# A fused cross-attention and routed-expert kernel: the slot sums of VectorE placed behind a clip

**Profile.** The page is one execution under the profiler, slowest core; times in us unless marked ns, Lnnn a source line. Parts: engine busy times, 40 slices in busy tenths (PEclk is TensorE's granted clock), DMA queues, the critical chain, the costliest instruction groups (busy, mean ns, idle before and its releaser), DMA issues.

```text
span 1388.2 us, 64656 instructions
## 1 busy us (share of the span) xinstructions
PE 1337.4 (96%) x26480; PEld 1211.9 (87%) x26480; DVE 1141.2 (82%) x2373; ACT 970.0 (70%) x1071; POOL 444.9 (32%) x566
## 2 busy tenths in 40 slices
PE   6999999999999999999999999999999999998596
PEld 5899988999889899898999989999999999997496
DVE  6778888888888888888888888888888888887574
ACT  6677767777777777777777777777777777775364
POOL 5423323323333322333323332222233333221265
PEclk9999999999999999999999999999999999999698
DMA  6343221222222222122222222212222222210132
GB/s 190 114 136 103 70 79 45 72 76 69 79 75 69 79 69 75 42 79 76 69 79 68 77 79 69 75 43 78 77 69 79 74 71 79 69 52 6 49 118 61
DMA packets 72610, 105.47 MB, mean 76 GB/s; under 512 B 7462, under 2 KB 52881, under 8 KB 72562
## 3 DMA queue, kind: packets, MB, share of 16 engines
q1 hardware_dynamic: 68834, 98.19, 23.4%
q0 software_dynamic: 3584, 6.62, 1.5%
q10 hardware_dynamic: 144, 0.00, 0.0%
HBM read 64.10 MB, written 41.60 MB: 76 GB/s over the span
## 4 chain that ended last, share of the span: by engine, by line
PE 85%; DVE 6%; ACT 3%; issue 3%; POOL 2%; DMA 1%; POOLq 0%; ACTq 0%; SPq 0%; DVEq 0%
PE ps L1307 42%; PE ps L1376 21%; PE ps L1397 18%; ACT ex L1209 2%; PE ps L1423 2%; POOL out L692 2%; DVE at_p L774 1%; DVE ex L821 1%; DVE kt_p L782 1%; PE ps L1412 1%; DVE cb L827 1%; DVE kt_p L780 1%; PE ps L1406 1%; PE ps L1319 0%; POOL dest L686 0%
## 5 line engine op out<-in xcount | busy, mean ns | idle before, releaser
L1209 ACT ACTIVATE ex<-ps,m_bias,m_scale 120x1600 f32<-120x1600 f32 (+1 forms) x384 | 648.5, 1689 | 169.2 <-PE ps L1376 164.2
L821 DVE TENSOR_SCALAR ex<-ex 120x1600 f32<-120x1600 f32 (+1 forms) x384 | 389.1, 1013 | 114.6 <-ACT ex L1209 114.6
L1376 PE MATMUL ps<-qbd,kt_p 32*120 32x200 f32 (+1 forms) x9216 | 339.8, 277 | 1.6 <-ACT ex L1209 1.0
L1376 PEld LDWEIGHTS ps<-qbd,kt_p 32*120 32x120 f32 (+1 forms) x9216 | 273.4, 179 | 71.8 <-ACT ex L1209 30.7
L1307 PE MATMUL ps<-wv_p,at_p 128*120 128x256 f32 (+1 forms) x2304 | 321.9, 289 | 1.8 <-DVE kt_p L782 0.3
L1307 PE MATMUL ps<-at_p,wk_p 128*128 128x362 f32 x1536 | 304.0, 340 | 0.0
L1307 PEld LDWEIGHTS ps<-wv_p,at_p 128*120 128x120 f32 (+1 forms) x2304 | 283.7, 182 | 19.6 <-DVE kt_p L782 6.5
L1307 PEld LDWEIGHTS ps<-at_p,wk_p 128*128 128x128 f32 x1536 | 249.3, 189 | 13.0
L645 POOL DMA_INDIRECT rec_d<-rec,slot_u x32 | 46.6, 1455 | 632.6 <-issue 330.5
L1397 PE MATMUL ps<-ex,v_pair 120*17 120x100 f32 x8192 | 199.7, 249 | 0.0
L1397 PEld LDWEIGHTS ps<-ex,v_pair 120*17 120x17 f32 x8192 | 180.0, 98 | 0.6 <-issue 0.4
(11 more groups left out here) (167 smaller groups left out, 1257.8 us busy)
## 6 DMA issues: line engine op xcount, KB each, us to landing
at_raw<-ctx_t SPq DMA_DIRECT2D x128, 361.0 KB, 3.0
rec_d<-zeros SPq DMA_DIRECT2D x32, 1040.0 KB, 5.8
recs<-rec_d SPq DMA_DIRECT2D x32, 130.0 KB, 2.1
x_all<-x SPq DMA_DIRECT2D x5, 640.0 KB, 7.5
x_in<-x SPq DMA_DIRECT2D x32, 100.0 KB
w_gu<-w_ffn SPq DMA_DIRECT2D x8, 352.0 KB, 3.6
rec_d<-rec,slot_u POOLq DMA_INDIRECT x32, 3.2
out<-y_out,dest POOLq DMA_INDIRECT x32, 2.5
```

What stands on the lines that cost most here:

```text
L821: dve.tensor_scalar(e, e, EXP_LO, EXP_HI, ALU.max, ALU.min).then_inc(clipped, 1)
L1209: ac.activation(ex[0:n, u % NE], sps[0:n], ACT.Exp, bias=column(m_bias, n, t, g), scale=column(m_scale, n, t, g)).then_inc(exped, 1)
L1376: last = pe.matmul(sps[0:n, i, m * HR * S:(m + 1) * HR * S], kt_p[rows, x_, c % 2, m, o:o + n], qbd[rows, y, m].rearrange("p h s -> p (h s ...
```

**Timings so far.**

| quantity | value |
|---|---|
| median of 3 | 1389.62 us (1389.24 to 1391.22) |
| profiled execution, its span | 1390.01 us, 1388.2 us |
| PE busy | 1337.4 us, 96% |
| DVE busy | 1141.2 us, 82% |
| ACT busy | 970.0 us, 70% |
| POOL busy | 444.9 us, 32% |
| scatter of the records on POOL (L645) | 32 times, mean 1455 ns |
| the same scatter, issue to landing | 3.2 us (median) |

**Reference program.**

```python
def reference(x, ctx_2048, mask, g_xattn, g_ffn, ...):
    # attention: q, k, v projections, scores clipped to +-50, softmax, output projection, layernorm
    x = x + tanh(g_xattn[0]) * xattn(layernorm(x), ctx_2048, mask, ...)
    # router: top 2 logits, softmax over both, expert = first, weight = its share
    # out = down_e(silu(gate_e(t)) * up_e(t)) * weight
    x = x + tanh(g_ffn[0]) * ffn(layernorm(x), router_w, gate_w, up_w, down_w)
    return x
```

**Change tried.** The function that finds the slots is cut in two: the read of the rank from PSUM stays at its place, ahead of the copy to v_pair and the clip of tile u = 10, and the product, the sum and the cast come after that clip. Behind the loop both halves stand together as before.

```diff
-            def find_slots(p, src):
+            def read_rank(p, src):
                 dve.wait_ge(ranked, p + 1)
                 dve.tensor_tensor(C, src, region_e[0:S], ALU.add).then_inc(rank_read, 1)
+
+            def find_slots(p):
                 dve.wait_ge(rank_read, p + 1)
                 route(p, dve.tensor_tensor(C, C, PICK, ALU.mult))
                 route(p, dve.tensor_reduce(slot_f[0:S], C, AX_X, ALU.add))
@@
                         if u == 10:
                             if more:
                                 dve.wait_ge(k_ready, (g + 1) * KC + KC)
-                            find_slots(q, small)
+                            read_rank(q, small)
@@
                     clip(b * UPB + u, u)
+                    if q is not None and u == 10:
+                        find_slots(q)
                     if v == 0 and more:
                         keys_second(g + 1, c + 1)
@@
-            find_slots(q, ps[0:S, 6, 0:E])
+            read_rank(q, ps[0:S, 6, 0:E])
+            find_slots(q)
             weigh(q)
...
-            find_slots(p, ps[0:S, 6, 0:E])
+            read_rank(p, ps[0:S, 6, 0:E])
+            find_slots(p)
```

**Estimate beforehand.** The prediction took TensorE, busy 96% of the span, to bound the attention loop. About 0.6 us lost at the head of each of 29 batches, 17 us on 1389.6 us, gave 1407 us, range 1391 to 1424.

**Outcome.** The edit cost 2.2% of the run time.

| | before | after |
|---|---|---|
| median | 1390.4 us | 1421.2 us (1420.26 to 1422.36) |
| ratio | | 1.0222, 95% interval 1.0209 to 1.0234 |
| span of the profiled execution | 1388.2 us | 1418.7 us |
| PE busy | 1337.4 us | 1341.4 us |
| DVE clip (L821), mean of 384 | 1013 ns | 1048 ns |

Each median is of four executions. The kernel became slower by 30.8 us, 1.06 us for each of the 29 batches (of 32) in whose attention loop the record of an earlier batch is finished. Both kernels have 64656 instructions.

The account below looks back on a forecast made before the run.

Parts of the forecast that it names:

- The clip comes forward by next to nothing.: VectorE at tenth key tile: taking 0.6 us of sums from before the clip gains almost nothing, since VectorE waits for TensorE.
- The slot is 2.4 us later.: VectorE's cast of the slot number, behind copy, clip and two sums, moves from 659.58 to near 662.0, 2.4 us later.
- GpSimd's row behind the scatter ends late.: Scatter, add_beta and two root steps on GpSimd, with 0.90 us idle ahead: root_d over near 666.9 instead of 665.41.
- It also waits until the scatter has landed: first_residual on VectorE also waits for the scatter's landing, 3.2 us, near 667.4 if counted from the scatter's end.
- 0.7 us late: first_residual on VectorE starts 0.3 to 1.1 us late, likeliest 0.7; about 0.6 us lost per batch, 17 us over 29.
- the margin of 0.12 us: Head of the next batch: TensorE starts projecting values 0.12 us after VectorE's second key split ends.
- the 0.90 us of idle time: GpSimd's idle time ahead of add_beta and the two root steps, taken to absorb part of the slot's 2.4 us delay.
- a longer add_beta beside the clip: GpSimd's add_beta (or the scatter) takes longer: 1.1 us a batch, 1421 us; no separate chance given.

**Why the prediction was right, and where its sum was too small.**

The prediction was slower, 1407 us with a range to 1424; 1421.2 us were measured. The way was right, and the likeliest size was little more than half of the true one.

- **"The clip comes forward by next to nothing."** Right. The idle time ahead of the copy in front of that clip grew from 0.35 to 0.94 us, which is the 0.6 us of sums that had left. The copy waits for TensorE in any case.
- **"The slot is 2.4 us later."** Right: its cast moved from 0.51 us ahead of the copy to 1.89 us behind it.
- **"GpSimd's row behind the scatter ends late."** Right, and this is the main cause. GpSimd's scatter of the token records waits for the slot. Behind it in GpSimd's order stand add_beta (a 100x256 addition to the next batch's tokens), wide_d and root_d (the two steps of a root), though none of them needs the slot. Measured from the copy, root_d was over 5.32 us later before the change and 7.34 us after it. first_residual, the VectorE instruction that reads root_d, now starts 0.18 us after root_d is over. The key splits stand behind it, and TensorE, which had waited for the split once, waits 26.0 us in 30 places. With first_residual behind the key splits, and everything else as in the changed kernel, the time was 1391.3 us, that of the kernel before (ratio 1.0002, 0.9993 to 1.0012).
- **"It also waits until the scatter has landed", which might be the later of the two.** That didn't happen. With add_beta ahead of a scatter that was as late as ever, the time fell to 1397.2 us, and first_residual started 2.59 us after the scatter's end without a wait. The prediction had put the landing 3.2 us behind that end, and only this made "0.7 us late" the likeliest. By root_d alone, whose end it put about 0.2 us behind the old start of first_residual, with the 0.18 us that passed between the two in the changed kernel, and less the margin of 0.12 us between the key split and TensorE's matmuls, its own sum would have been about 0.24 us a batch, 7 us in all. So that 1407 us came as near as it did is in part luck: a landing counted too late stood in for a root_d counted 0.5 us too early (6.8 us behind the copy, where 7.34 us were measured).
- **"0.7 us late, so about 0.6 us a batch, 17 us."** Too small; this is the term that was mis-sized. In a batch of the first half first_residual came 0.89 us later against the copy; in the mean of the 29 batches it was 1.03 us, as it was about 1.1 us in the second half. The loss was 1.06 us a batch. The prediction moved GpSimd's row by 2.4 us, less the 0.90 us of idle time, and kept its durations as they were. But the row had moved beside other instructions of VectorE. add_beta now meets the clip of the last tile, which takes 1.40 us instead of 0.99 (1.58 in the second half), and everything on VectorE behind it is at least 0.4 us late. wide_d meets that clip and the split behind it and takes 1.83 us instead of 0.66, ending 0.12 us after the split; root_d alone became shorter, 0.62 instead of 1.18. The prediction had "a longer add_beta beside the clip" as a reason for 1421 us; what grew was the clip, and wide_d.
- The two meetings were taken away one at a time. With add_beta out of the way 6.3 us were left, with wide_d on ScalarE 14.4 us, with both 2.0 us, of 30.8. So add_beta behind the scatter is the dearer one: it holds the clip, and, being itself in the row, it puts wide_d behind the clip.

The Trainium skill (SBUF — State Buffer, section "SBUF: two separate sides") says that GpSimd shares one pair of ports with VectorE as an exclusive lock. It bears on VectorE's instructions in a two-port mode, and on those with two SBUF inputs where GpSimd's instruction reads SBUF; whichever of the two starts first holds the pair for its whole instruction. By that rule add_beta holds the clip, and the clip and then the two-input split hold wide_d; the trace agrees with 1.40 against 0.99 us and 1.83 against 0.66 us. That the clip runs in a two-port mode no view here shows. The start times in the profile don't always tell who holds: in the kernel before, root_d started 0.15 us ahead of the clip, and it was root_d that took long (1.18 us) and not the clip (0.99).

That VectorE's own time behind the clip was the cause can be left aside: with the cast alone behind the clip, 0.15 us of work, 1415.6 us were measured, 24.7 of the 30.8 us. In the changed kernel itself the clip of the last tile starts 4.3 us after the copy, as before the change, so the sums had delayed nothing up to there: VectorE had idled 0.46 us for ScalarE in front of the instruction behind them. Of the 2.0 us left with both meetings taken away, the trace points to the work moved to ScalarE for some 1.6: VectorE's next split then starts 0.03 us behind a ScalarE cast that this work had pushed back. No run tests that.

**What to carry to other kernels.**

Before moving a small producer behind a larger instruction, ask who waits for it on another engine and what else stands in that engine's order behind the wait; work that doesn't need the value (here add_beta, and the roots) is held with it. Instructions that are moved in time must be costed beside their new neighbours, not with their old durations. And where a critical hand-over (the key split) stands behind a value from another engine, put it ahead: with that the late root cost nothing, 1391.3 us.

**What the runs showed of the hardware.**

How long a short GpSimd instruction (wide_d, 100x1 elements) took went with its lead on VectorE's clip, within one execution. With add_beta ahead of the scatter and the rest as changed, it took 0.34 us in 13 batches where it started 0.16 to 0.18 us ahead of the clip. It took 1.16 to 1.19 us, to just behind the end of the clip, in 4 batches where it started 0.08 to 0.15 us ahead. It took 1.90 to 1.93 us, to the end of the split behind the clip, in 11 batches where it started 0.04 to 0.07 us ahead. In one more it started 0.16 us behind the start of the clip and took 1.78 us. The lead that is enough isn't the same for every instruction: root_d, 0.57 us long in the kernel with first_residual behind the key splits, took 1.18 us with a lead of 0.15 us in the kernel before.

Holding goes both ways. In the changed kernel a GpSimd add of 100x256 that started 0.20 us ahead of the clip made the clip 0.4 us longer, and one that started 0.01 us ahead made it 0.6 us longer; with the add elsewhere, the clip took 0.99 to 1.04 us.

The scatter itself became shorter with the change, 1109 ns in the mean instead of 1455. In the kernel before, in 15 of the 29 batches, it started 0.12 to 0.34 us behind the start of the clip of tile 10 and took 1.61 to 1.99 us; one such row:

```profile
1122.97 1.81 POOL L645 DMA_INDIRECT rec_d<-rec,slot_u  x1 [22.18 <-issue]
```

In the 14 others it started 0.02 to 0.04 us ahead of that clip and took 1.15 us. After the change it starts at least 2.36 us behind the start of that clip and takes 1.09 to 1.10 us in 27 of the 29. That gain was worth nothing, as the row behind it was later by more.
